# Attention with a gated projection on one core: fourteen projection tiles begun in the last trip, and the last four heads' sums transposed on TensorE

## The chip, the core and the metric

One core of a Trainium2 chip runs the whole program. Its engines work beside each other and wait for one another through semaphores: TensorE (PE in the rows, with its weight loads as PEld), VectorE (DVE), ScalarE (ACT), GpSimd (POOL), and SyncE (SP), which here issues nearly all transfers. The metric is the device time of one execution in microseconds (us); lower is better.

## What is computed

```python
x = L0_attn_hidden_states                       # (2, 1024, 512) float32
xn = _layernorm(x, axis=-1)
# attention: 32 heads of 16, causal, with a linear position bias
q, k, v = split(xn @ w_attn + b_attn)
scores = einsum('bqhd,bkhd->bhqk', q, k) / 16 + slopes * (pos_k - pos_q)
attn = softmax(where(causal, scores, -inf))
s = einsum('bhqk,bkhd->bqhd', attn, v).reshape(2, 1024, 512) @ w_proj + b_proj
# a feed-forward layer with low-rank additions, as a gate
g = silu(xn @ kernel + bias + lora_terms)
out = x + s * g
```

The change concerns the last two lines: the division by the softmax sums, the projection with `w_proj`, and `x + s * g`.

## The kernel before, in words

A first stage (to about 172 us) normalises x, makes the gate g (kept in DRAM), and prepares the first queries, keys and values. Then come 4 trips of 4 steps. A trip handles 8 heads (128 of the 512 columns of the attention's output); step u of a trip handles 4 of these heads (u % 2) for one of the two batches (u // 2). A step has 12 units: 4 for the first 512 queries (chunk 0) and 8 for the second 512 (chunk 1). In a unit TensorE makes the scores of 4 heads against 128 keys in two pairs (L819 to L827), ScalarE takes their exponential (L1169), and TensorE multiplies by the values into one accumulator, `accp` (L843). Each head has 16 value columns interleaved with 16 columns of ones, so that `accp` holds outputs and softmax sums together. At a chunk's end VectorE copies `accp` to `raw` (L1403), and SP stores the outputs to `att` and the sums to DRAM (L505, L507).

Between these, in the same units, TensorE does work for later steps: the scores whose maxima VectorE finds (L782, L793; VectorE L1367), the queries and keys three steps ahead (L744), values (L759). In the last trip this work runs out: step 0 still has all of it, step 1 makes no queries and keys, step 2 only the maxima of its first six units, step 3 nothing. The function `fill` and the table `FILL` say at which unit each piece stands; every engine's instructions run in the order in which the code lists them.

Three banks `fillp` in PSUM are a ring for all of this extra work. `next_bank` takes the next one and waits for the reader of what it held.

The division is done per part (table `PARTS`): 8 heads of one batch. The sums go from DRAM to `sums_t` (SP, `sums_in`), VectorE takes reciprocals (`inverse`, L1480), SP stores them and reads them back spread over 16 rows per head (`store_inverses`, `inverses`), and VectorE multiplies (`normalise`, L1488). GpSimd then adds the value bias and splits the result in two float16 pieces (`pieces_of_part`, L1593 to L1599), which the projection reads from `att`. Only the last batch's last part is cut by chunk: the first chunk's round trip runs in step 3 and the second chunk's after it, and ScalarE and VectorE split those two themselves (L1193, L1514).

The projection of a tile of 128 tokens (16 tiles) is four parts k, one for each trip's 128 columns; a part is three 128x512 matmuls (L946). The part k = 3 needs the last trip's heads. Tiles 0 to 7 stand in units of steps 2 and 3 of the last trip (table `PROJ_AT`), tiles 8 to 15 behind the last step (`proj_late`). For each tile GpSimd or VectorE first makes x + g times the projection's bias (`add_projection_bias`, L404, L406); `proj_out` on VectorE then multiplies the projection by g (L1500) and adds (L1503), and SP stores the tile (`outputs`, L569).

Of the kernel before, what the change touches and what calls it, by code (L numbers as in the profile page):

```python
# [13 lines left out]
P = 128  # L14
# [57 lines left out]
def slots(t, at):  # L72
# [19 lines left out]
PARTS = [(dt, b, 0, CHUNKS) for dt in range(DTS) for b in range(BATCH)][:-1] + [(DTS - 1, BATCH - 1, c, 1) for c in range(CHUNKS)]  # L92
LAST = len(PARTS) - 1
LINKS = 3
# [4 lines left out]
INVERSE_LAST, NORMAL_LAST = 8, NU - 1  # L99
WP_AT = 12  # L100
EARLY = QT

PROJ_AT = {(2, 6): [(0, 0), (0, 1), (0, 2)], (2, 7): [(1, 0), (1, 1), (1, 2)], (2, 8): [(2, 0), (2, 1), (2, 2)],
# [3 lines left out]

# [62 lines left out]
def attention_and_gate(nc, x, w_qk, w_v, b_qk, b_v, w_proj, b_proj, gate, w_ffn, b_ffn, lora_a, lora_b,  # L170
                       lora_as, lora_bs, ident_d, ident16_d, identb_d, mask_d, maskb_d, alibi_d, pick_d, ones_d, out):
    ctx = ExitStack()
    with ctx:
# [60 lines left out]
        inv_t = sb("inv_t", [P, 2, 64], F32)  # L234

# [85 lines left out]
        s_op = sem("s_op")  # L321
        s_y = sem("s_y")
        s_gated = [sem(f"s_gated{i}") for i in range(2)]
        s_xb = [sem(f"s_xb{i}") for i in range(2)]
# [49 lines left out]
        gated = [t[:, :, :].rearrange("p k n -> p (k n)") for t in (wqk[1], wv)]  # L374
        sums = [sums_t[:, p % 2, 0:32 * part[3]] for p, part in enumerate(PARTS)]
        inv = [inv_t[:, p % 2, 0:32 * part[3]] for p, part in enumerate(PARTS)]

# [16 lines left out]
        def add_projection_bias(engine, who, i):  # L394

            nth = i % EARLY
            if nth == 0:
                engine.wait_ge(s_bp, 16)
            if nth % 4 == 0:
                engine.wait_ge(s_xg[i // 4], 32)  # L400
            to = xt[i // 4][:, i % 4, :]
            if nth:
                engine.wait_ge(s_xb[who], nth)
            engine.tensor_tensor(gated[who], gt[i // 4][:, i % 4, :], bfb[:, :], ALU.mult).then_inc(s_gated[who], 1)  # L404
            engine.wait_ge(s_gated[who], nth + 1)
            engine.tensor_tensor(to, to, gated[who], ALU.add).then_inc(s_xb[who], 1)  # L406
# [5 lines left out]
        max_banks, misc_banks, scale_banks, proj_banks, late_banks = [], [], [], [], []  # L412
# [6 lines left out]
        def _(sp):  # L419
# [131 lines left out]
            def inverses(p):  # L551

                sp.wait_ge(s_invst, 16 * (p + 1))
                dt, b, c, chunks = PARTS[p]
# [3 lines left out]
                src = inv_d[dt * DT_HEADS:(dt + 1) * DT_HEADS, b * SEQ + c * CH:b * SEQ + (c + chunks) * CH]  # L558
                sp.dma_start(invb[b][:, c * CH:(c + chunks) * CH],
                             bass.AP(tensor=src.tensor, offset=src.offset,  # L560
                                     ap=[[TOK, DT_HEADS], [0, HD], [1, chunks * CH]])).then_inc(s_invb, 16)
# [17 lines left out]
            def step(trip, u, last):  # L579
# [7 lines left out]
                if last and u == 2:  # L587
                    store_inverses(p)
                    inverses(p)
                    sp.wait_ge(s_v, vs.n)  # L590
                    load_four(gt, g_d, 1)
# [20 lines left out]
                if last and u == 2:  # L612
                    for i in range(2, 4):
                        load_four(xt, x, i)
                        load_four(gt, g_d, i)
                if last and u == 3:
                    sums_in(LAST - 1)
                    store_inverses(LAST - 1)
                    inverses(LAST - 1)
                    outputs(0, 4)  # L620
# [9 lines left out]
            sums_in(LAST)  # L630
            store_inverses(LAST)
            inverses(LAST)
            outputs(4, NT)
# [3 lines left out]
        def _(pe):  # L637
# [302 lines left out]
            projs = Tally()  # L940

            def proj_part(i, to, k):
                b, c = i // QT, i % QT // CT
                at = i % CT * P
                for wa, xa in PASSES:
                    m = pe.matmul(to[:, :], atp[:, k, b, c, xa, at:at + P], wpp[wa][:, k, :],  # L946
                                  start=(k == 0 and (wa, xa) == PASSES[0]),
                                  stop=(k == KT - 1 and (wa, xa) == PASSES[-1]))
                return m

            proj_at = {}

            def proj_early(i, k):

                if (i, k) == (0, 0):
                    pe.wait_ge(s_wpp, 1)
                    pe.wait_ge(s_athi, LAST - 3)
                    pe.wait_ge(s_atlo, LAST - 3)
                if (i, k) == (0, KT - 1):
                    pe.wait_ge(s_athi, LAST - 1)  # L960
                    pe.wait_ge(s_atlo, LAST - 1)
                if k == 0:
                    proj_at[i] = next_bank(proj_banks, s_y, projs)
                m = proj_part(i, proj_at[i], k)
# [731 lines left out]
```

## Time and profile before

| what | us |
|---|---|
| median of 3 runs | 715.84 |
| lowest and highest of them | 713.47, 717.29 |
| the profiled execution, whole | 713.83 |
| its span, first to last instruction | 711.8 |
| TensorE busy in the span | 647.1 (91%) |
| VectorE busy | 524.7 (74%) |
| ScalarE busy | 436.3 (61%) |
| GpSimd busy | 177.7 (25%) |

The profile shows one execution. Its whole time is 2.0 us more than its span, and 2.0 us less than the median. The busy shares are means over stages that differ: the text below goes by stretches of the last trip. The last trip begins at 555.84 us, where the copy of the accumulator ends the step before; its four steps and what follows them take the last 156 us of the span.

### The profile page before, as it was taken

The numbers are of one execution on the slowest core, as the hardware profiler recorded it, in microseconds if no ns is written. First come the engines' busy times: TensorE is split into PE (matmuls) and PEld (weight loads), VectorE is DVE, ScalarE is ACT, GpSimd is POOL, SyncE is SP. The second block draws the span as 40 slices with busy tenths as digits, with TensorE's granted clock in tenths as the row PEclk, the third lists the DMA queues.
The fourth block names the chain that finished last, engine by engine and source line by source line (L and its number), as shares of the span: only waits on it lengthen the run. The fifth ranks groups of instructions, "written<-read, shape, count | busy, mean of one in ns | idle before, by whom it ended". The sixth has DMA issues, their size and how long they took to land.

```text
span 711.8 us, 17605 instructions
## 1 busy us (share of the span) xinstructions
PE 647.1 (91%) x7385; PEld 325.2 (46%) x7385; DVE 524.7 (74%) x895; ACT 436.3 (61%) x582; POOL 177.7 (25%) x148
## 2 busy tenths in 40 slices
PE   2479989999989999999999999999999998899994
PEld 1257723334444545545454555545454452433341
DVE  6887046673887888788878878887887888765546
ACT  4683111114868777787878778787867777655720
POOL 3577000000262132014203201420330054026000
PEclk9999989999999999999999999999999999999998
DMA  8931331131020221113021111202141122047034
GB/s 318 280 99 47 103 76 46 71 110 60 10 85 12 72 63 41 41 53 92 10 73 50 48 47 45 90 19 74 46 168 38 39 81 76 12 100 245 10 100 178
DMA packets 48710, 57.43 MB, mean 81 GB/s; under 512 B 19632, under 2 KB 26040, under 8 KB 48376
## 3 DMA queue, kind: packets, MB, share of 16 engines
q1 hardware_dynamic: 46328, 52.12, 23.3%
q10 hardware_dynamic: 2304, 4.20, 1.6%
q8 instruction: 59, 0.97, 0.6%
q14 instruction: 19, 0.16, 0.1%
HBM read 29.09 MB, written 9.11 MB: 54 GB/s over the span
## 4 chain that ended last, share of the span: by engine, by line
PE 73%; DVE 13%; DMA 4%; issue 3%; SPq 2%; POOL 2%; ACT 2%; ACTq 0%; DVEq 0%
PE accp L843 17%; PE fillp L744 12%; PE fillp L782 10%; PE stp L819 9%; DVE tops L1367 8%; PE stp L902 6%; PE fillp L759 6%; PE fillp L946 3%; PE stp L827 2%; PE fillp L793 2%; PE stp L905 2%; POOL qks L1546 1%; DMA sc<-inv_d 1%; DMA sc<-raw 1%; SPq L479 1%
## 5 line engine op out<-in xcount | busy, mean ns | idle before, releaser
L1367 DVE TENSOR_REDUCE tops<-fillp 128x4 f32<-128x512 f32 x576 | 371.3, 686 | 125.0 <-PE fillp L782 86.7
L1169 ACT ACTIVATE probs<-stp,exp_scale 128x1024 f32<-128x1024 f32 (+3 forms) x384 | 329.9, 897 | 78.8 <-PE stp L827 60.2
L843 PE MATMUL accp<-probs,va 128*32 128x512 f32 (+3 forms) x1536 | 164.5, 500 | 3.2 <-DVE raw L1403 3.2
L819 PE MATMUL stp<-qks 53*128 53x512 f16 (+3 forms) x768 | 128.4, 330 | 3.5 <-ACT probs L1169 3.4
L782 PE MATMUL fillp<-qks 51*128 51x512 f16 (+3 forms) x832 | 120.0, 315 | 11.2 <-DVE tops L1367 10.7
L744 PE MATMUL fillp<-xs,wqks 128*128 128x256 f16 (+1 forms) x696 | 95.6, 288 | 5.3 <-POOL wqks L1554 5.3
L819 PEld LDWEIGHTS stp<-qks 53*128 53x128 f16 x768 | 37.8, 93 | 97.9 <-issue 60.6
L782 PEld LDWEIGHTS fillp<-qks 51*128 51x128 f16 x832 | 42.5, 93 | 78.1 <-DVE tops L1367 65.9
L744 PEld LDWEIGHTS fillp<-xs,wqks 128*128 128x128 f16 x696 | 64.0, 98 | 30.1 <-issue 12.2
L1535 POOL CAST pieces<-qk 128x512 f16<-128x512 f32 x32 | 19.6, 611 | 210.0 <-ACT qk L1073 210.0
L827 PE MATMUL stp<-maskb,identb 64*128 64x64 bf16 (+1 forms) x1024 | 63.9, 202 | 0.0
L793 PE MATMUL fillp<-identb,maskb 64*128 64x64 bf16 x1024 | 56.4, 189 | 0.0
L827 PEld LDWEIGHTS stp<-maskb,identb 64*128 64x128 bf16 x1024 | 48.8, 95 | 15.6
L1073 ACT ACTIVATE qk<-fillp,bqk,qk_back 128x256 f32<-128x256 f32 (+1 forms) x58 | 34.0, 586 | 35.5 <-PE fillp L744 22.3
L902 PE MATMUL stp<-att,xs 128*128 128x512 f16 x192 | 49.1, 396 | 4.2 <-DMA sc<-raw 4.2
L759 PE MATMUL fillp<-wvs,xs 128*128 128x128 f16 x768 | 48.1, 219 | 3.3 <-DVE tops L1367 3.3
L793 PEld LDWEIGHTS fillp<-identb,maskb 64*128 64x128 bf16 x1024 | 45.6, 95 | 10.6 <-issue 0.3
L1144 ACT ACTIVATE probs<-raw 128x512 f32<-128x512 f32 x16 | 10.1, 629 | 64.7 <-DVE raw L1413 64.7
L843 PEld LDWEIGHTS accp<-probs,va 128*32 128x32 f32 x1536 | 30.4, 108 | 42.3 <-issue 27.7
L759 PEld LDWEIGHTS fillp<-wvs,xs 128*128 128x128 f16 x768 | 43.1, 98 | 6.5 <-DVE tops L1367 5.2
L1554 POOL TENSOR_TENSOR wqks<-wqk,wqks 128x512 f16<-128x512 f32 x8 | 9.5, 1183 | 114.8 <-ACT wqks L1045 114.8
L1538 POOL TENSOR_TENSOR pieces<-qk,pieces 128x512 f16<-128x512 f32 x32 | 37.0, 1157 | 2.6
(147 smaller groups left out, 537.2 us busy)
## 6 DMA issues: line engine op xcount, KB each, us to landing
qks<-pieces SPq DMA_DIRECT2D x192, 64.0 KB
g_d<-probs ACTq DMA_DIRECT2D x16, 256.0 KB, 2.0
att<-raw SPq DMA_DIRECT2D x32, 128.0 KB
sc<-inv_d SPq DMA_DIRECT2D x7, 512.0 KB
probs<-in_L_attn_hidden_states SPq DMA_DIRECT2D x2, 1024.0 KB, 11.3
att<-w_qk SPq DMA_DIRECT2D x1, 2048.0 KB, 12.1
wqk<-w_qk SPq DMA_DIRECT2D x8, 256.0 KB, 3.0
xs<-g_d SPq DMA_DIRECT2D x2, 1024.0 KB, 8.9
```

The lines of the kernel that those rows point to most:

```text
L744: m = pe.matmul(bank[:, 0:n], wqks[g][:, wa, k, :], xs[:, xa, k, b * SEQ + lo:b * SEQ + lo + n], start=(k == 0 and (wa, xa) == PASSES[0]), ...
L759: m = pe.matmul(bank[:, t * P:(t + 1) * P], xs[:, xa, k, (b * QT + tt + t) * P:(b * QT + tt + t + 1) * P], wvs[:, wa, k, :], start=(k == 0 ...
L782: m = pe.matmul(to[half][:, at:at + w], q_of(u, half, ROWS_MAX, pair, t * P, (t + 1) * P), k_of(u, half, ROWS_MAX, pair, first * P, first ...
L793: m = pe.matmul(to[half][:, lo:lo + HALF], maskb[rows, e, :], identb[rows, e, e * HALF:(e + 1) * HALF], start=False, stop=(e == 1))
L819: m = pe.matmul(stp[pairs.n % 2][:, j, 0:w], k_of(u, j, ROWS_ALL, pair, kb * P, (kb + 1) * P), q_of(u, j, ROWS_ALL, pair, (c + 1) * CH - w ...
L827: m = pe.matmul(stp[pairs.n % 2][:, j, 0:own], identb[rows, e, :], maskb[rows, e, 0:own], start=False, stop=(e == 1))
L843: m = pe.matmul(accp[VC * h:VC * (h + 1), CH - w:CH], va[b][:, kb, g * HG + h, :], probs[(exps.n // 2 - 1) % 3][:, h, 0:w], start=(kb == 0 ...
L902: m = pe.matmul(ring[i % 4], xs[:, xa, k, i * P:(i + 1) * P], wfs[:, wa, k, :], start=(k == 0 and (wa, xa) == PASSES[0]), stop=False)
L1073: act.activation(qk[:, lo:lo + n], bank[:, 0:n], ACT.Identity, bias=bqk[g][:, 0:1], scale=qk_back[:, 0:1])\
L1169: act.activation(buf[:, 2 * pair:2 * pair + 2, 0:w], stp[i % 2][:, :, 0:w], ACT.Exp, scale=exp_scale[:, 0:1]).then_inc(s_exp, 1)
L1367: dve.tensor_reduce(tops[:, at:at + CT], bank[:, :].rearrange("p (s n) -> p s n", n=P), AX.X, ALU.max)\
L1538: pool.tensor_tensor(pieces[:, 1, part], qk[:, part], pieces[:, 0, part], ALU.subtract).then_inc(s_lo, 1)
```

## The change

- Tiles 0 to 13 are each cut in two sums. The first parts (k = 0, 1 for tiles 0 to 3; k = 0, 1, 2 for tiles 4 to 13) are made ahead and taken out of PSUM into one of five buffers (old weight tiles): by ScalarE for tiles 0 to 8, by VectorE, which adds the bias too, for tiles 9 to 13 (`part_out`). GpSimd multiplies by g and adds to x (`add_ahead`: three instructions a tile for tiles 0 to 8, two for the others, in place of two for tiles 0 to 7). The rest of a tile is made later in a bank of its own, and `proj_out` adds it. Tiles 14 and 15 stay whole.
- `PROJ_AT` begins in step 1 (tiles 0 to 3, 24 matmuls there), goes on in step 2 (75 matmuls where 51 stood) and step 3 (51 where 45 stood); 42 stand behind the last step where 96 stood.
- The last batch's last heads are cut differently. Chunk 0 of all 8 heads (`LAST`) goes its round trip in step 3 and through GpSimd. Of chunk 1, the four heads of step 2 (`ROUND_ODD`) go their round trip at the start of step 3; the four heads of step 3 take none: TensorE turns their sums into columns from `raw` (4 small float32 matmuls), VectorE takes reciprocals and repeats them 16 times, TensorE turns them back (4 more), VectorE multiplies.
- SP: gate tiles 4 to 7 load in step 1 where they loaded in step 2; 8 outputs are issued before step 3's last store where 4 were; the store of the last sums stays.
- GpSimd does the last addition of tiles 12 and 14.

```diff
-PARTS = [(dt, b, 0, CHUNKS) for dt in range(DTS) for b in range(BATCH)][:-1] + [(DTS - 1, BATCH - 1, c, 1) for c in range(CHUNKS)]
+PARTS = [(dt, b, 0, CHUNKS, DT_HEADS) for dt in range(DTS) for b in range(BATCH)][:-1]\
+    + [(DTS - 1, BATCH - 1, 1, 1, HG), (DTS - 1, BATCH - 1, 0, 1, DT_HEADS)]
...
+LAST_AT = {ROUND_ODD: (1, 5), LAST: (7, 10)}
...
+AHEAD, BY_ACT, BUFFERS = 14, 9, 5
+def split_at(i):
+    return KT - 2 if i < CT else KT - 1
...
+PROJ_AT = {(1, 0): firsts(0), (1, 2): firsts(1), (1, 4): firsts(2), (1, 6): firsts(3),
+           (2, 0): firsts(4), (2, 2): firsts(5), (2, 4): firsts(6), (2, 6): firsts(7), (2, 8): firsts(8),
...
             def outputs(lo, hi):
                 for i in range(lo, hi):
-                    sp.wait_ge(s_res, i + 1)
+                    pooled = sum(j <= i for j in END_POOL)
...
-            for half in range(2):
-                proj_late(half, range(KT - 1))
-                pe.wait_ge(s_endhi, half + 1)
-                pe.wait_ge(s_endlo, half + 1)
-                proj_late(half, [KT - 1])
+            split_parts(2 * DTS)
+            for i in (8, 9):
+                in_ring(i, KT - 1)
+            pe.wait_ge(s_acc_free, chunks.n + 1)
+            for t in range(CT):
+                m = pe.matmul(accp[:, t * HG:(t + 1) * HG], raw[CHUNKS - 1][:, t * P:(t + 1) * P], ident[:, 1:P:VC],
+                              start=True, stop=True)
+            m.then_inc(s_sel, 1)
+            in_ring(10, KT - 1)
...
+            pe.wait_ge(s_selinv, 2)
+            for t in range(CT):
+                m = pe.matmul(accp[HALF:P, t * P:(t + 1) * P], inv_rows[:, t, :], ident[:, :], start=True, stop=True)
+            m.then_inc(s_spread, 1)
+            all_of(*firsts(14), *firsts(15))
+            pe.wait_ge(s_endhi, 1)
+            pe.wait_ge(s_endlo, 1)
+            all_of((12, KT - 1))
+            in_ring(13, KT - 1)
+            all_of((14, KT - 1), (15, KT - 1))
...
+            def part_out(i):
+                act.wait_ge(s_ahead, i + 1)
+                if i >= BUFFERS:
+                    act.wait_ge(s_added, i + 1 - BUFFERS)
+                act.activation(ahead_t[i % BUFFERS], ahead_banks[i][:, :], ACT.Identity, scale=back_proj[:, 0:1])\
+                   .then_inc(s_part_act, 1)
...
             step(DTS - 1, u, True)
+            pieces_of_part(LAST)
+            for i in range(13, NT):
+                add_ahead(i)
+            for i in END_POOL:
+                pool.wait_ge(s_y, i + 1)
+                pool.tensor_tensor(tile_of(xt, i), tile_of(gt, i), tile_of(xt, i), ALU.add).then_inc(s_res_pool, 1)
```

What this moves on TensorE, in step 1 of the last trip, units 0 and 1: `stp<-qks` are scores, `stp<-maskb` their mask, `fillp<-qks` the scores for maxima, `accp<-probs` the product with the values, `fillp<-sc,att` the projection. Before:

```order
L782 MATMUL fillp<-qks 128x512 x2
L793 MATMUL fillp<-identb,maskb 128x64 x4
L819 MATMUL stp<-qks 128x384 x2
L827 MATMUL stp<-maskb,identb 128x64 x2
L827 MATMUL stp<-maskb,identb 128x128 x2
L819 MATMUL stp<-qks 128x384 x2
L827 MATMUL stp<-maskb,identb 128x64 x2
L827 MATMUL stp<-maskb,identb 128x128 x2
L782 MATMUL fillp<-qks 128x512 x2
L843 MATMUL accp<-probs,va 32x512 x4
```

The same place in the changed kernel:

```order
L809 MATMUL fillp<-qks 128x512 x2
L820 MATMUL fillp<-identb,maskb 128x64 x4
L846 MATMUL stp<-qks 128x384 x2
L854 MATMUL stp<-maskb,identb 128x64 x2
L854 MATMUL stp<-maskb,identb 128x128 x2
L976 MATMUL fillp<-sc,att 128x512 x6
L846 MATMUL stp<-qks 128x384 x2
L854 MATMUL stp<-maskb,identb 128x64 x2
L854 MATMUL stp<-maskb,identb 128x128 x2
L809 MATMUL fillp<-qks 128x512 x2
L870 MATMUL accp<-probs,va 32x512 x4
```

Six projection matmuls now stand between the two pairs of scores, which is where a step with queries and keys has twelve half-wide ones. Behind the last product of the last step (`accp<-probs`), with the banks numbered, TensorE had, before:

```order
L843 MATMUL accp<-probs2,va1 32x128 x4
L946 MATMUL fillp0<-sc2,att 128x512 x9
L946 MATMUL fillp1<-sc2,att 128x512 x9
L946 MATMUL fillp2<-sc2,att 128x512 x9
L946 MATMUL stp0<-sc2,att 128x512 x9
L946 MATMUL fillp0<-sc2,att 128x512 x3
L946 MATMUL fillp1<-sc2,att 128x512 x3
L946 MATMUL fillp2<-sc2,att 128x512 x3
L946 MATMUL stp0<-sc2,att 128x512 x12
L946 MATMUL stp1<-sc2,att 128x512 x18
L946 MATMUL accp<-sc2,att 128x512 x9
```

and has now (`accp<-ident,raw1` turns the sums, `accp<-ident,inv_rows` turns their reciprocals back):

```order
L870 MATMUL accp<-probs2,va1 32x128 x4
L976 MATMUL fillp2<-sc2,att 128x512 x3
L976 MATMUL fillp0<-sc2,att 128x512 x3
L1051 MATMUL accp<-ident,raw1 128x4 x4
L976 MATMUL fillp1<-sc2,att 128x512 x3
L976 MATMUL stp0<-sc2,att 128x512 x3
L1061 MATMUL accp<-ident,inv_rows 64x128 x4
L976 MATMUL stp0<-sc2,att 128x512 x9
L976 MATMUL stp1<-sc2,att 128x512 x12
L976 MATMUL fillp2<-sc2,att 128x512 x3
L976 MATMUL stp0<-sc2,att 128x512 x3
L976 MATMUL stp1<-sc2,att 128x512 x3
```

The long run of projection work there is replaced by short pieces, with the two groups of small matmuls among them. On VectorE, the end of the last step and what follows it: `raw<-accp` is the accumulator's copy, `inv_end` and `inv_rows` are the reciprocals. Now:

```order
L1553 SCALAR_TENSOR_TENSOR wqks<-fillp,back_proj,bfb 128x512
L1546 SCALAR_TENSOR_TENSOR sc<-att,scale,sc 128x512
L1458 COPY raw<-accp 128x512
L1560 SCALAR_TENSOR_TENSOR xs<-fillp,back_proj,xs 128x512
L1564 TENSOR_TENSOR xs<-xs 128x512
L1575 RECIPROCAL inv_end<-accp 128x16
L1577 COPY inv_rows<-inv_end 128x256
L1560 SCALAR_TENSOR_TENSOR xs<-fillp,back_proj,xs 128x512
L1564 TENSOR_TENSOR xs<-xs 128x512
L1581 SCALAR_TENSOR_TENSOR sc<-att,scale,accp 64x512
```

Before, a reciprocal of sums that had come through DRAM stood between the copy and the normalisation (L1488), and all eight late tiles behind them:

```order
L1488 SCALAR_TENSOR_TENSOR sc<-att,scale,sc 128x512
L1403 COPY raw<-accp 128x512
L1514 SCALAR_TENSOR_TENSOR att<-sc,bvs,att 128x512
L404 TENSOR_TENSOR wv<-qks,bfb 128x512
L406 TENSOR_TENSOR xs<-xs,wv 128x512
L1480 RECIPROCAL inv_t<-sums_t 128x32
L1488 SCALAR_TENSOR_TENSOR sc<-att,scale,sc 128x512
L1514 SCALAR_TENSOR_TENSOR att<-sc,bvs,att 128x512
L1500 SCALAR_TENSOR_TENSOR xs<-fillp,back_proj,xs 128x512
L1503 TENSOR_TENSOR xs<-xs 128x512
```

The tiles 8 to 10 now stand inside the division's chain, and the normalisation of chunk 0 (the L1546 row) stands behind the taking out of tile 13 (the L1553 row above it).

## Rows read from the trace of the kernel before

**Rows 1.** Chain that ended last, from 680 us: start us, us, what.

```profile
685.21 2.15 DMA sums_d<-raw
...
687.37 2.02 DMA sums_t<-sums_d
...
689.42 0.36 DVE inv_t L1480
...
689.80 1.82 DMA inv_d<-inv_t
...
691.64 4.28 DMA sc<-inv_d
```

**Rows 2.** Stretches of the last trip: length, PE, PEld, DVE, ACT, POOL busy us (x), PEclk, DMA.

```profile
555.84:569.80 13.96, 13.68 (x178) 6.28 (x176) 11.91 (x20) 10.46 (x15) 1.77 (x2) 1.00 0.07 24
555.84:587.37 31.53, 30.49 (x422) 15.42 (x419) 26.75 (x46) 23.45 (x33) 12.20 (x10) 1.00 0.18 56
587.37:617.34 29.97, 26.03 (x375) 12.15 (x373) 24.81 (x44) 21.20 (x29) 7.49 (x6) 1.00 0.15 46
617.34:632.16 14.82, 11.72 (x142) 4.21 (x142) 11.70 (x20) 9.25 (x12) 0.00 (x0) 0.88 0.30 68
632.16:652.83 20.67, 20.66 (x171) 7.77 (x168) 10.90 (x15) 10.06 (x14) 16.88 (x11) 1.00 0.67 214
652.83:664.24 11.41, 11.41 (x103) 4.33 (x100) 4.30 (x6) 6.25 (x9) 0.27 (x1) 1.00 0.21 77
664.24:680.50 16.26, 15.52 (x146) 4.94 (x142) 12.85 (x20) 13.31 (x15) 0.00 (x0) 1.00 0.07 18
680.50:711.80 31.30, 20.90 (x100) 9.32 (x96) 16.42 (x25) 1.44 (x2) 0.00 (x0) 0.90 0.45 154
```

**Rows 3.** TensorE in time: start, length, line, tiles, shapes, count, idle before.

```profile
92.41 2.72 PE L902 MATMUL stp<-att,xs 128*128 128x512 f16 x6 [4.21 <-DMA sc<-raw]
...
627.53 1.94 PE L843 MATMUL accp<-probs,va 128*32 128x512 f32 x8 [0.80 <-DVE raw L1403]
...
632.47 2.12 PE L946 MATMUL fillp<-sc,att 128*128 128x512 f16 x9
```

**Rows 4.** VectorE in time, while GpSimd adds tiles too.

```profile
645.65 1.60 DVE L1503 TENSOR_TENSOR sc<-sc 128x512 f32<-128x512 f32 x1
...
647.95 0.98 DVE L1503 TENSOR_TENSOR sc<-sc 128x512 f32<-128x512 f32 x1
```

**Rows 5.** GpSimd in time, in the same stretch.

```profile
645.43 1.27 POOL L406 TENSOR_TENSOR qks<-qks,wqk 128x512 f32<-128x512 f32 x1
646.79 1.60 POOL L404 TENSOR_TENSOR wqk<-xs,bfb 128x512 f32<-128x512 f32 x1
```

**Rows 6.** Groups by line, shapes apart: busy us, mean ns of one, idle before and releaser.

```profile
L1593 POOL TENSOR_SCALAR sc<-sc,bvs 128x1024 f32<-128x1024 f32 x7 | 19.9, 2846 | 64.7 <-DVE sc L1488 64.7
L1535 POOL CAST pieces<-qk 128x512 f16<-128x512 f32 x32 | 19.6, 611 | 210.0 <-ACT qk L1073 210.0
L1538 POOL TENSOR_TENSOR pieces<-qk,pieces 128x512 f16<-128x512 f32 x32 | 37.0, 1157 | 2.6
L1193 ACT ACTIVATE att<-sc,bvs 128x512 f16<-128x512 f32 x2 | 1.4, 721 | 15.9 <-DVE sc L1488 15.9
L1500 DVE SCALAR_TENSOR_TENSOR xs<-fillp,back_proj,xs 128x512 f32<-128x512 f32 x7 | 5.2, 748 | 8.2 <-PE fillp L946 8.2
L1503 DVE TENSOR_TENSOR xs<-qks,xs 128x512 f32<-128x512 f32 x4 | 2.8, 692 | 0.1
```

**Rows 7.** Two groups of four float32 matmuls early in the program, in time.

```profile
66.14 0.60 PE L687 MATMUL stp<-ident,small 128*32 128x128 f32 x4
66.67 0.43 PE L691 MATMUL stp<-ident,raw 32*128 32x32 f32 x4
```

**Rows 8.** SP's issues of outputs, in time.

```profile
679.22 2.19 SPq L569 DMA_DIRECT2D out<-sc  x4
...
699.64 10.05 SPq L569 DMA_DIRECT2D out<-xs  x8
```

More of the change, by code:

```diff
@@ L321, in attention_and_gate @@
         s_op = sem("s_op")
+        s_ahead = sem("s_ahead")
+        s_part_act = sem("s_part_act")
+        s_part_dve = sem("s_part_dve")
+        s_steps = sem("s_steps")
+        s_added = sem("s_added")
+        s_res_pool = sem("s_res_pool")
+        s_sel = sem("s_sel")
+        s_selinv = sem("s_selinv")
+        s_spread = sem("s_spread")
         s_y = sem("s_y")
-        s_gated = [sem(f"s_gated{i}") for i in range(2)]
-        s_xb = [sem(f"s_xb{i}") for i in range(2)]
         s_res = sem("s_res")
@@ L589, in step @@
                     inverses(p)
-                    sp.wait_ge(s_v, vs.n)
-                    load_four(gt, g_d, 1)
+                if last and u == 3:
+                    sums_in(ROUND_ODD)
+                    store_inverses(ROUND_ODD)
+                    inverses(ROUND_ODD)
                 if trip == DTS - 2 and u == 3:
@@ L615, in step @@
                         load_four(gt, g_d, i)
+                if last and u == 1:
+                    sp.wait_ge(s_v, vs.n)
+                    load_four(gt, g_d, 1)
                 if last and u == 3:
[L617 to L620, printed above, removed]
+                    sums_in(LAST)
+                    store_inverses(LAST)
+                    inverses(LAST)
+                    outputs(0, QT)
                 early_loads(trip + (u + 1) // STEPS, (u + 1) % STEPS)
@@ L938, in fill, with projected @@
                     neg_part(trip, not plan.far)
-            projs = Tally()
-            def proj_part(i, to, k):
+            def projected(i, k):
+                ahead = i < AHEAD and k < split_at(i)
+                to = (ahead_banks if ahead else last_banks)[i]
                 b, c = i // QT, i % QT // CT
                 at = i % CT * P
+                first = split_at(i) if i < AHEAD and not ahead else 0
+                last = split_at(i) - 1 if ahead else KT - 1
                 for wa, xa in PASSES:
@@ L946, in proj_part @@
                     m = pe.matmul(to[:, :], atp[:, k, b, c, xa, at:at + P], wpp[wa][:, k, :],
[L947 to L953, printed above, removed]
+                                  start=(k == first and (wa, xa) == PASSES[0]),
+                                  stop=(k == last and (wa, xa) == PASSES[-1]))
@@ L1176, in step @@
                             empty(trip, u, n, plan)
+                        if pair == 0 and last and n:
+                            for i, k in PROJ_AT.get((u, n - 1), ()):
+                                if i < BY_ACT and k == split_at(i) - 1:
+                                    part_out(i)
                     used.add()
@@ L1465, in step @@
                         normalise(p)
-                    if last and u == 3 and n == INVERSE_LAST:
-                        inverse(LAST - 1)
                     if last:
@@ L1471, in step @@
                                 proj_out(i)
-                    if last and u == 3 and CT <= n < NU - 1:
-                        add_bias(1, EARLY + n - CT)
-                    if last and u == 3 and n == NORMAL_LAST:
-                        normalise(LAST - 1)
+                            if k == split_at(i) - 1 and i >= BY_ACT:
+                                part_out(i)
+                    if last and u == 3:
+                        for p, (first, second) in LAST_AT.items():
+                            if n == first:
+                                inverse(p)
+                            if n == second:
+                                normalise(p)
                 acc_out(trip, 1)
@@ L1618, in step @@
                     split_proj()
+                if last and u == 2:
+                    add_ahead(4)
                 if part_before(trip, u) is not None:
                     pieces_of_part(part_before(trip, u))
-                if last and u == 1:
-                    for i in range(CT):
-                        add_projection_bias(pool, 0, i)
-                if last and u == 2:
-                    for i in range(CT, EARLY):
-                        add_projection_bias(pool, 0, i)
+                if last and u:
+                    for i in ((0, 1, 2, 3), (5, 6, 7, 8), (9, 10, 11, 12))[u - 1]:
+                        add_ahead(i)
             for trip in range(DTS - 1):
```

209 lines of the change are left out of this document (125 added, 84 removed), and 3 rows, old and new, of the table PROJ_AT.

## The prediction

> **What bounds the kernel now.** I read the chain of work that ended last first, from 680 us on. There the reader is to see a round trip through DRAM and no engine: the last chunk's sums go out (2.15 us), come back (2.02), become reciprocals (0.36), go out (1.82) and come back spread over rows (4.28), 10.6 us in a line [rows 1]. Behind it stand eight late tiles on VectorE, each a multiplication and an addition, 0.75 + 0.69 = 1.44 us [rows 6], and the last transfer: SP's last issue ends at 709.69 [rows 8], 2.1 us before the span ends. Then I read the stretches of the last trip [rows 2]. From the last product of attention at 680.5 to the end are 31.3 us. TensorE has 20.9 us of work there, hidden under the round trip. In the steps before it TensorE is the bound in two stretches (20.66 of 20.67 us and 11.41 of 11.41 busy) and not in two others: 26.03 of 29.97 us in step 1, and 11.72 of 14.82 in the first six units of step 2, where it waits for VectorE's maxima and runs at a mean granted clock of 0.88.
>
> So the change takes work and a round trip out of the 31.3 us and puts TensorE work where it partly idles. The sum is what the steps grow, less what the end shrinks.
>
> **Step 1: 24 more matmuls.** A projection matmul is 2.12 / 9 = 0.235 us [rows 3], so they are 5.6 us of TensorE time. Step 0 shows what such a step costs: it holds twelve half-wide matmuls at the same four units, as much work in columns, read out by ScalarE in the same way, and takes 31.53 us against 29.97 [rows 2]. That is +1.6. Bounds: 0, if all of it fell in the 3.9 idle us, and 5.6, if none did. I take 1.6, the nearest row.
>
> **Step 2, first six units: 27 more.** The same units of step 0 take 13.96 us with 18 such matmuls' worth; nine more at 0.235 make 16.1, against 14.82 now: +1.3. The low clock there (eight products in 1.94 us [rows 3]) should go, as TensorE no longer pauses. Bounds 0 and 27 x 0.235 = 6.3.
>
> **Step 2, last six units.** 48 matmuls where 51 stood: -0.7. Unit 7 loses its nine and becomes ScalarE's, which also takes out tile 7 there: +0.4, an estimate from the 0.72 us of such an instruction [rows 6] half hidden. VectorE finishes tiles 0 to 5 before it copies the accumulator, where it finished four. Its additions meet GpSimd: 0.98 to 1.60 us instead of 0.69 [rows 4, 6], so with two to six of them late the copy, and the first product of step 3 behind it, waits 0 to 1.8 us. I take 0.9. Together +0.6.
>
> **Step 3.** 21 matmuls where 27 stood in the first four units, all TensorE's: -1.4. In the other eight 30 for 18: +2.8, less the 0.7 us that TensorE idles there (15.52 of 16.26 [rows 2]): +2.1. The two round trips here have room: reciprocals of chunk 0 are asked for at unit 7 and used at unit 10. On SP the eight outputs are issued at 0.55 us each (2.19 for four [rows 8]), before the last store, which comes later still. Together +0.7.
>
> The steps grow by 1.6 + 1.3 + 0.6 + 0.7 = 4.2 us; the last product ends at about 684.7.
>
> **The end.** TensorE first waits for GpSimd's pieces of chunk 0. VectorE multiplies chunk 0 only behind tile 13's taking out, two instructions of 0.75. Then GpSimd works on 512 columns: half of 2.85, 0.61 and 1.16 [rows 6], so 3.2. With some 0.4 for the handing over that is 5.1 us from the last part of tile 13. TensorE has about 1.3 us left from that point (a pair of scores and the two narrowest products; eight wide ones are half of 1.94 us at full clock [rows 3]). So it waits 3.8 us. Queued behind that wait: all of tiles 8 to 13, the turning of the sums, and VectorE and SP after them.
>
> Then the chain on VectorE: part of tile 8 (0.7), tile 8 (1.44), reciprocals (0.36), their spreading (0.4, an estimate from 0.69 for twice as much), tile 9 (1.44), the multiplication (0.75), tile 10 (1.44), the low piece (0.75), tile 11 (1.44), tile 12 without addition (0.75), tile 13 (1.44), tile 14 (0.75): 11.7 us. The two turnings by TensorE, some 0.6 us each by the nearest groups (0.43 and 0.60 for four [rows 7]), and ScalarE's high piece (0.72 [rows 6]) lie beside tiles 8 to 10. TensorE's own list of 42 matmuls (9.9 us) and the turnings (1.2) makes 11.1 and is nearly as long. Last, GpSimd's addition of tile 14 (1.27 [rows 5]), two issues (1.1) and the 2.1 us to the end: 4.5. The end is 3.8 + 11.7 + 4.5 = 20.0 us where it was 31.3: -11.3.
>
> Two costs come on top. GpSimd works on tiles 13 to 15 during this chain, six instructions, and meets five of VectorE's that read two SBUF tensors (the additions of tiles 8 to 11, the low piece). At 0.29 to 0.91 us each [rows 4, 6] that is 0 (if they miss each other) to 4.5; I take 1.4, as a good part falls while VectorE waits for TensorE. And the 3.8 us pause: after an idle of 4.21 us TensorE's next six matmuls took 2.72 us where 1.41 is usual, 1.3 more [rows 3]. Bounds 0 and 2.6 (twelve such); I take 0.9, as VectorE's chain hides some. The Trainium skill (TensorE: Matmul & The Clock Gate, Why this matters for your kernels) warns of idle gaps between bursts of matmuls, since the engine then falls to 1.2 GHz. The row of the 4.21 us agrees; by the rule this cost is certain, and the sum would be some 1 us worse.
>
> **The sum:** 4.2 - 11.3 + 1.4 + 0.9 = -4.8 us against the profiled execution's 713.83, so 709.0. That execution lies 2.0 under the median of 715.84; on the median it would be 711.0. I forecast between the two: 710.0.
>
> **Rivals.**
> 1. *The covers hold.* VectorE and GpSimd miss each other (-1.4, and -0.9 at the copy) and the clock stays up (-0.9): -8.0, so 706.8. For it: VectorE idles half of the end stretch (16.42 busy of 31.3 [rows 2]). Against: GpSimd gets 43 instructions on tiles where it had 16, some of them in that chain.
> 2. *A wait on GpSimd takes the place of the wait on DRAM.* The five meetings cost the upper row's 0.91 each (4.5 in place of 1.4) and the copy in step 2 waits 1.8: +4.0, so -0.8 and 714.0. For it: 1.60 us beside 0.69. The Trainium skill (SBUF — State Buffer, SBUF: two separate sides) says that VectorE with two SBUF inputs and GpSimd lock each other out of a shared port for a whole instruction. By that rule a meeting can cost a GpSimd instruction of 1.27, and the sum would be +0.2, about the time before. The rows show 0.29 and 0.91, less than that.
> 3. *Slower.* The ring of three banks is the mechanism: in steps 1 and 2 a projection bank is held until ScalarE, which first finishes an exponential, has read it, and the maxima need the other two. If TensorE then hides none of the 24 and 27 matmuls, they cost 11.9 us instead of 2.9: +9.0, so +4.2 and 719.0. It is slower than before from 7.7 us shown. For it: in these stretches TensorE already waits for the maxima. Against: step 0 has the same pattern and hides three quarters.
>
> **How the numbers follow.** A measurement of this kernel tells 0.5% (3.6 us) from no change. Forecast 0.44 (0.31 faster by more than that, 0.13 within), rival 1 0.28 (all faster), rival 2 0.18 (0.02 faster, 0.16 within), rival 3 0.10 (0.08 slower, 0.02 within). So faster 0.61, same 0.31, slower 0.08. The range leaves out half of rival 1's better end and rival 3: 704.5 to 715.5.
>
> **What would show it.** In the changed trace: step 1 about 31.5 us long, step 2's first six units about 16, the last product near 684.7, then a TensorE pause of nearly 4 us that ends with GpSimd, tile 14 multiplied some 12 to 14 us after that, and the end 4.5 us later. If the pause is missing, the end gains up to 3.8 more; if step 1 takes 34 us or more, rival 3 is at work; if VectorE's additions at the end take 1.2 us and more throughout, rival 2.

## The result and the profile after

The changed kernel takes 712.26 us in the median of 20 runs, the kernel before 714.04 in 20 runs beside it: a ratio of 0.9968, 95% interval 0.9954 to 0.9982, or some 2 us less. That is inside the predicted range of 704.5 to 715.5, within 0.5% of no change, and less than half of the 4.8 us forecast. The profiled execution took 712.73 us with a span of 710.6.

The stretches of the last trip in the changed kernel, cut at the same points as [rows 2] (columns: length, then busy us of PE, PEld, DVE, ACT, POOL with instruction counts, PEclk, DMA share, GB/s):

```profile
588.19:619.67 31.48, 30.82 (x398) 13.69 (x397) 25.78 (x44) 23.87 (x32) 15.27 (x12) 1.00 0.20 69
619.67:635.88 16.21, 15.57 (x171) 5.85 (x171) 11.89 (x20) 10.93 (x15) 3.81 (x3) 1.00 0.22 65
635.88:656.00 20.12, 19.96 (x167) 7.57 (x164) 11.92 (x16) 11.58 (x16) 16.79 (x11) 1.00 0.60 209
656.00:667.80 11.80, 10.19 (x97) 3.77 (x94) 8.53 (x11) 6.24 (x9) 9.17 (x7) 1.00 0.07 25
667.80:686.34 18.54, 18.54 (x158) 5.82 (x154) 6.02 (x8) 13.57 (x15) 8.29 (x7) 1.00 0.41 145
686.34:710.60 24.26, 14.51 (x62) 7.09 (x58) 14.78 (x20) 0.72 (x1) 14.14 (x11) 0.79 0.25 93
```

Step 1 is 1.5 us longer than before, step 2's first six units 1.4 longer and now at the full clock, the last six 0.55 shorter, step 3 0.4 and 2.3 longer: +5.0 in all. The last stretch, from the last product to the end, went from 31.3 to 24.3: -7.0. The difference of -2.0 agrees with the medians. (The two spans, 711.8 and 710.6, differ by 1.2 only, since this execution came to step 1 0.8 us later, at 588.19 for 587.37, ahead of anything that the change moves.) The forecast had +4.2 and -9.0. The clock of that last stretch is the column to look at: 0.79, where it was 0.90.

TensorE in time there (start, length, line, operation, tiles, shapes, count, idle before; the float32 turnings, L1051 and L1061, count twice in this view, so that x8 is four of them):

```profile
685.34 1.06 PE L870 MATMUL accp<-probs,va 128*32 128x256 f32 x16
690.28 2.67 PE L976 MATMUL fillp<-sc,att 128*128 128x512 f16 x6 [3.88 <-issue]
692.75 1.70 PE L1051 MATMUL accp<-ident,raw 128*128 128x4 f32 x8
694.31 1.44 PE L976 MATMUL fillp<-sc,att 128*128 128x512 f16 x3
695.54 1.49 PE L976 MATMUL stp<-sc,att 128*128 128x512 f16 x3
696.96 1.19 PE L1061 MATMUL accp<-ident,inv_rows 128*64 128x128 f32 x8
698.08 4.71 PE L976 MATMUL stp<-sc,att 128*128 128x512 f16 x21
```

The pause of 3.88 us is there, as forecast. Behind it every group is slow, at about 0.45 us a wide matmul, until the 21 matmuls at 698.08 go at 0.224 again. Six matmuls that take 1.45 us at full clock took 2.67. The granted clock shows the same: 0.50, the lower of the two levels (1.2 of 2.4 GHz), and then 1.00.

```profile
690.70:697.00 6.30, 6.30 (x21) 3.15 (x19) 4.00 (x6) 0.00 (x0) 6.14 (x5) 0.50 0.12 43
698.08:704.00 5.92, 5.92 (x29) 2.71 (x29) 5.38 (x8) 0.72 (x1) 0.97 (x2) 1.00 0.34 130
```

VectorE in the same stretch:

```profile
686.53 0.68 DVE L1458 COPY raw<-accp 128x512 f32<-128x512 f32 x1
691.71 0.75 DVE L1560 SCALAR_TENSOR_TENSOR xs<-fillp,back_proj,xs 128x512 f32<-128x512 f32 x1 [4.50 <-PE fillp L976]
692.50 0.80 DVE L1564 TENSOR_TENSOR xs<-xs 128x512 f32<-128x512 f32 x1
694.49 0.26 DVE L1575 RECIPROCAL inv_end<-accp 128x16 f32<-128x16 f32 x1 [1.19 <-PE accp L1051]
694.78 1.13 DVE L1577 COPY inv_rows<-inv_end 128x256 f32<-128x256 f32 x1
...
696.61 0.98 DVE L1564 TENSOR_TENSOR xs<-xs 128x512 f32<-128x512 f32 x1
698.19 0.75 DVE L1581 SCALAR_TENSOR_TENSOR sc<-att,scale,accp 64x512 f32<-64x512 f32 x1 [0.60 <-PE accp L1061]
...
702.82 0.75 DVE L1560 SCALAR_TENSOR_TENSOR qks<-stp,back_proj,qks 128x512 f32<-128x512 f32 x1 [0.33 <-PE stp L976]
...
704.27 1.20 DVE L1564 TENSOR_TENSOR xs<-qks,xs 128x512 f32<-128x512 f32 x1
705.39 1.40 DVE L1560 SCALAR_TENSOR_TENSOR qks<-stp,back_proj,qks 128x512 f32<-128x512 f32 x2
```

Here VectorE waits for TensorE four times after the pause has ended: until 691.71 for tile 8, then 1.19, 0.60 and 0.33 us. Its own additions are only partly long (0.80, 0.98, 1.20 beside GpSimd; 0.69 alone).

GpSimd, which ends the pause at 690.28, works on chunk 0's pieces (L1662 to L1668), then on tile 13:

```profile
686.71 1.56 POOL L1662 TENSOR_SCALAR sc<-sc,bvs 128x512 f32<-128x512 f32 x1 [3.14 <-DVE sc L1546]
...
689.03 1.15 POOL L1668 TENSOR_TENSOR att<-sc,att 128x512 f16<-128x512 f32 x1
690.14 1.26 POOL L1690 TENSOR_TENSOR wqks<-wqks,qks 128x512 f32<-128x512 f32 x1
```

At the start of step 3 TensorE waits 1.61 us for the copy of the accumulator, and VectorE comes to that copy late, as it finishes tiles 4 and 5 first:

```profile
659.79 0.64 PE L870 MATMUL accp<-probs,va 128*32 128x512 f32 x4 [1.61 <-DVE raw L1458]
```

```profile
654.71 0.98 DVE L1564 TENSOR_TENSOR sc<-sc 128x512 f32<-128x512 f32 x1
...
658.07 0.98 DVE L1564 TENSOR_TENSOR qks<-xs,qks 128x512 f32<-128x512 f32 x1
658.97 0.68 DVE L1458 COPY raw<-accp 128x512 f32<-128x512 f32 x1
```

### The profile page after: what moved, and what is told of

It is laid out like the page before. It is cut to its first block, busy times and chain, and to the rows that moved or that the text cites. A ratio compares the mean times of both kernels' runs of the same rounds, so it can differ in the third digit from the quotient of the medians.

```text
span 710.6 us, 17674 instructions
## 1 busy us (share of the span) xinstructions
PE 651.2 (92%) x7401; PEld 326.4 (46%) x7401; DVE 522.6 (74%) x884; ACT 441.5 (62%) x590; POOL 217.7 (31%) x178
## 4 chain that ended last, share of the span: by engine, by line
PE 76%; DVE 11%; DMA 3%; issue 2%; SPq 2%; POOL 2%; ACT 2%; ACTq 0%; DVEq 0%
PE accp L870 17%; PE fillp L771 12%; PE fillp L809 10%; PE stp L846 9%; DVE tops L1422 7%; PE stp L929 6%; PE fillp L786 6%; PE fillp L976 5%; PE stp L854 3%; PE fillp L820 2%; PE stp L932 2%; POOL qks L1612 1%; DMA sc<-raw 1%; SPq L500 1%; PE stp L727 1%
## 5 line engine op out<-in xcount | busy, mean ns | idle before, releaser
L976 PE MATMUL fillp<-sc,att 128*128 128x512 f16 x162 | 41.3, 394 | 4.0 <-issue 3.9
## 6 DMA issues: line engine op xcount, KB each, us to landing
probs<-in_L_attn_hidden_states SPq DMA_DIRECT2D x2, 1024.0 KB, 11.7
```

## The experiments

The end took 24.3 us where 22.3 were forecast, and the steps grew by 5.0 where 4.2 were. For the 2.0 us at the end two causes were in question. *Clock*: TensorE, slow behind its pause, sets the end. *GpSimd*: its instructions on tiles 13 to 15 hold VectorE's additions. A third question was the pause itself. Ratios are to the kernel before, timed beside each group of runs.

**The changed kernel again**, as the base of the first three.

> The changed kernel beside the one before, on the chip that the next three use. Both theories (the low clock behind TensorE's pause, or GpSimd's work beside VectorE, as the reason why the end is 2 us longer than summed) expect what was measured: about 0.997 of the time before, a pause of 3.9 us behind the last product, and the first six projection matmuls after it in 2.67 us.

Measured: 712.94 us, ratio 0.9974 (0.9959 to 0.9988). Its trace shows the same pause, 3.88 us, and the same slow groups behind it, the first six matmuls in 2.72 us. But here the low clock lasted longer, past 698:

```profile
689.87:698.00 8.13, 8.13 (x27) 4.70 (x28) 4.48 (x6) 0.00 (x0) 7.89 (x6) 0.50 0.09 33
```

From the start of the last copy to the end it is 711.0 - 686.11 = 24.89 us in this trace and 710.6 - 686.53 = 24.07 in the first. VectorE's waits for TensorE behind the pause are 0.77, 1.24, 1.36 and 0.32 us, 3.7 in all, where the first trace has 2.85 (counted as in the table below).

**Work in the pause.** Sixteen matmuls into a bank that nobody reads, between the last product and the wait; all else as it is.

```diff
+            pe.wait_ge(s_exp, 2 + pairs.n)
+            for _ in range(16):
+                pe.matmul(ring[3], atp[:, 0, 1, 1, 0, 0:P], wpp[0][:, 0, :], start=True, stop=True)
             split_parts(2 * DTS)
```

> Sixteen matmuls that nobody reads (3.8 us) stand in the pause behind the last product; the wait for GpSimd's pieces is as it was. Theory of the clock: the matmuls behind the pause run at full clock, six in 1.41 us in place of 2.67 and the two turnings of sums in half their time, and the end comes 1.5 to 2.5 us earlier. Theory of GpSimd's work: what stretches VectorE's chain is still there, and the time moves by less than 0.5 us.

Measured: 710.39 us, ratio 0.9936 (0.9915 to 0.9957), 2.6 us under the changed kernel. TensorE in time:

```profile
686.54 3.63 PE L1048 MATMUL stp<-sc,att 128*128 128x512 f16 x16
690.48 1.45 PE L976 MATMUL fillp<-sc,att 128*128 128x512 f16 x6 [0.32 <-issue]
691.77 0.95 PE L1054 MATMUL accp<-ident,raw 128*128 128x4 f32 x8
692.59 0.81 PE L976 MATMUL fillp<-sc,att 128*128 128x512 f16 x3
693.23 0.81 PE L976 MATMUL stp<-sc,att 128*128 128x512 f16 x3
694.83 1.09 PE L1064 MATMUL accp<-ident,inv_rows 128*64 128x128 f32 x8 [0.79 <-DVE inv_rows L1580]
```

The wait for GpSimd ends at the same point (690.48 for 690.28), and behind it the same five groups take 1.45 + 0.95 + 0.81 + 0.81 + 1.09 = 5.11 us in place of 8.49. The granted clock from 690.48 to 697 is 1.00, where it was 0.50. Useless work made the kernel faster, so the clock is a cause. From the last copy to the end it is 709.3 - 686.73 = 22.57 us, 1.5 less than in the first trace of the changed kernel and 2.3 less than in the second. VectorE in the same run shows what comes out from under it:

```profile
692.12 1.39 DVE L1567 TENSOR_TENSOR xs<-xs 128x512 f32<-128x512 f32 x1
...
693.70 1.07 DVE L1580 COPY inv_rows<-inv_end 128x256 f32<-128x256 f32 x1
...
695.47 1.05 DVE L1567 TENSOR_TENSOR xs<-xs 128x512 f32<-128x512 f32 x1
...
698.12 1.42 DVE L1567 TENSOR_TENSOR xs<-xs 128x512 f32<-128x512 f32 x1
```

VectorE now waits 0.15 us for TensorE in place of 2.85, and the additions of tiles 8 to 10 and the copy all meet GpSimd: 1.39, 1.05 and 1.42 us, and 1.07.

**The pause taken away.** Chunk 0 is multiplied by its reciprocals one unit earlier, ahead of tile 13's taking out instead of behind it.

```diff
-LAST_AT = {ROUND_ODD: (1, 5), LAST: (7, 10)}
+LAST_AT = {ROUND_ODD: (1, 5), LAST: (7, 9)}
```

> VectorE multiplies chunk 0 at unit 9 of step 3, ahead of tile 13's taking out, in place of unit 10. The round trip was asked for 1.85 + 4.7 us before that, so it has just come back. GpSimd's pieces then end 2 to 3 us earlier and the pause shrinks from 3.9 to about 1 us. Theory of the clock and the pause together: the clock stays up or falls later, and the end comes 3 to 5 us earlier. If the pause alone counted: 2 to 3 us. If VectorE now waits for the round trip at unit 9, tile 13 is late and at most 1 us is gained.

Measured: 708.00 us, ratio 0.9910 (0.9887 to 0.9934), 4.9 us under the changed kernel. TensorE and GpSimd in time:

```profile
687.46 1.46 PE L976 MATMUL fillp<-sc,att 128*128 128x512 f16 x6 [1.05 <-issue]
```

```profile
683.88 1.56 POOL L1662 TENSOR_SCALAR sc<-sc,bvs 128x512 f32<-128x512 f32 x1
```

GpSimd begins 2.8 us sooner, the pause shrinks from 3.88 to 1.05 us, and the clock stays up. From the end of the pause to tile 14's multiplication it is 14.3 us, as in the run with the filled pause, where the changed kernel needs 15.8.

**Real work in the pause.** The 18 matmuls of tiles 14 and 15 that wait for nothing are moved ahead of the wait.

```diff
+            pe.wait_ge(s_exp, 2 + pairs.n)
+            for i, bank in zip((11, 14, 15, 12), ring):
+                last_banks[i] = bank
+            all_of(*firsts(14), *firsts(15))
             split_parts(2 * DTS)
...
-            pe.wait_ge(s_exp, 2 + pairs.n)
-            for i, bank in zip((11, 14, 15, 12), ring):
-                last_banks[i] = bank
...
-            all_of(*firsts(14), *firsts(15))
             pe.wait_ge(s_endhi, 1)
```

> The 18 matmuls of tiles 14 and 15 (4.2 us) stand in the pause, ahead of the wait for GpSimd, and no longer between the sums' turning and the last parts. Theory of the clock: as with idle matmuls in the pause 1.5 to 2.5 us earlier, and up to 1 us more since TensorE's list behind the pause is shorter. Theory of GpSimd's work: less than 1 us.

Measured: 710.79 us, ratio 0.9943 (0.9920 to 0.9966), 2.2 us under the changed kernel. TensorE in time:

```profile
687.44 1.46 PE L976 MATMUL fillp<-sc,att 128*128 128x512 f16 x6
...
697.29 1.44 PE L976 MATMUL stp<-sc,att 128*128 128x512 f16 x3 [4.42 <-DVE att L1586]
...
699.81 2.77 PE L976 MATMUL stp<-sc,att 128*128 128x512 f16 x6
```

The first pause is covered, but the work is missed later: TensorE idles 4.42 us before the low piece (the second float16 half of the last heads' outputs, from VectorE) and runs the last tiles slowly. The low clock moved; part of the gain came all the same.

**The copy first.** At the end of step 2 VectorE copies the accumulator before it finishes tiles 4 and 5.

```diff
-                    if last:
+                    if last and (u, n) != (2, NU - 1):
                         for i, k in PROJ_AT.get((u, n), ()):
...
                 acc_out(trip, 1)
+                if last and u == 2:
+                    for i, k in PROJ_AT[u, NU - 1]:
+                        proj_out(i)
```

> At the end of step 2 VectorE copies the accumulator before it finishes tiles 4 and 5, in place of after. Theory: the 1.61 us that the first product of step 3 waits for that copy are on the path, so the kernel is 1.2 to 1.6 us faster than the changed one (0.995 of the time before). Rival: the wait only moves (tiles 4 to 7 are then late, and TensorE waits for a bank of the ring, or the sums' round trip is late), and less than 0.5 us is gained.

Measured: 711.17 us, ratio 0.9961 (0.9941 to 0.9981), against 0.9968 and 0.9974 of the changed kernel: less than expected, and the intervals overlap. In time, TensorE and then VectorE:

```profile
656.79 0.82 PE L976 MATMUL fillp<-sc,att 128*128 128x512 f16 x3 [0.37 <-DVE xs L1563]
```

```profile
655.39 0.69 DVE L1458 COPY raw<-accp 128x512 f32<-128x512 f32 x1 [0.44 <-PE accp L870]
```

The wait of 1.61 us is gone and one of 0.37 for a bank has come. From the copy that ends step 0 to the one that ends step 3 it is 684.64 - 587.45 = 97.19 us, where the changed kernel's second trace has 686.11 - 587.76 = 98.35: 1.2 less. So that wait was worth 1.2 us in the trace, and the medians show 0.5 to 0.9.

**Sums by DRAM again.** The last four heads' sums take the old round trip (out, reciprocal, out, back); the projection stays cut as in the change.

```diff
+PARTS.append((DTS - 1, BATCH - 1, 1, 1, HG))
...
-            dve.reciprocal(inv_end[:, :], accp[:, 0:CT * HG]).then_inc(s_selinv, 1)
+            inverse(END)
...
-            dve.wait_ge(s_spread, 1)
+            normalise(END)
```

> The last four heads' sums go through DRAM as in the kernel before, all else as in the changed kernel. Theory: the turning on TensorE waits behind the 3.9 us pause and runs at the low clock, so that it ends 12 us after the accumulator's copy, as late as the round trip of 10.6 us and its waits would; the time is that of the changed kernel within 0.7 us. Rival: the sums on chip are what the end gained from; then it is 3 us slower or more.

Measured: 712.67 us, ratio 0.9978 (0.9959 to 0.9997): the same as the changed kernel. VectorE in time waits for the transfer, not for TensorE:

```profile
696.67 0.75 DVE L1545 SCALAR_TENSOR_TENSOR sc<-att,scale,sc 64x512 f32<-64x512 f32 x1 [4.29 <-DMA sc<-inv_d]
```

From the end of the last copy to the end of the last division it is 697.42 - 684.61 = 12.8 us here and 698.94 - 687.21 = 11.7 in the changed kernel. Behind the pause, the sums on chip were hardly quicker than those through DRAM.

**Sums by DRAM, pause taken away.** Both edits together.

```diff
+PARTS.append((DTS - 1, BATCH - 1, 1, 1, HG))
...
+LAST_AT = {ROUND_ODD: (1, 5), LAST: (7, 9)}
```

> As the run before, with chunk 0 multiplied at unit 9. Theory: without the pause the round trip is what the end waits for, so this gains little (0 to 1.5 us) over the changed kernel, and is 3 us or more slower than the same with the sums on chip (708.0 beside 714.9 before). Rival: the round trip is hidden by tiles 8 to 10 either way, and this is as fast as that within 1 us.

Measured: 712.32 us, ratio 0.9978 (0.9954 to 1.0001), where the sums on chip give 0.9910. TensorE in time:

```profile
700.64 1.44 PE L984 MATMUL stp<-sc,att 128*128 128x512 f16 x3 [7.64 <-DVE att L1578]
```

Now the round trip is what ends last, and TensorE waits 7.64 us for what comes of it, then runs these three matmuls in 1.44 us, at the low clock again. So the on-chip sums are worth about 5 us, but only once the pause is gone: the same division then takes 694.28 - 687.17 = 7.1 us (early division, last copy to last division).

**GpSimd made small.** Its instructions on tiles 13 to 15 work on 8 of 512 columns; the other columns of these tiles lack what GpSimd would add to x.

```diff
-                t, g, to = ahead_t[i % BUFFERS], tile_of(gt, i), tile_of(xt, i)
+                w = 8 if i >= 13 else HID
+                t, g, to = ahead_t[i % BUFFERS][:, 0:w], tile_of(gt, i)[:, 0:w], tile_of(xt, i)[:, 0:w]
```

> GpSimd's six instructions on tiles 13 to 15 behind the last step work on 8 columns in place of 512 (the sums of these tiles are left out so far). Theory of the clock: VectorE's additions at the end take 0.69 us again, but they mostly lie beside the slow matmuls; 0.5 to 1 us is gained. Theory of GpSimd's work: 2 us or more.

Measured: 712.88 us, ratio 0.9981 (0.9960 to 1.0003): no gain. VectorE in time:

```profile
691.15 0.69 DVE L1564 TENSOR_TENSOR xs<-xs 128x512 f32<-128x512 f32 x1
...
693.44 0.29 DVE L1577 COPY inv_rows<-inv_end 128x256 f32<-128x256 f32 x1
...
697.48 0.75 DVE L1581 SCALAR_TENSOR_TENSOR sc<-att,scale,accp 64x512 f32<-64x512 f32 x1 [2.36 <-PE accp L1061]
```

The additions are back at 0.69 us and the copy at 0.29, but VectorE only waits longer for the slow TensorE: 2.36 us where it waited 0.60 and, in the trace whose low clock lasted as long as here, 1.36. In the changed kernel GpSimd's meetings lie under TensorE's low clock. The GpSimd theory falls as the cause of the miss, and so does the smaller gain of 0.5 to 1 that the clock theory gave it.

**Step 1 made light.** Only 8 of its 24 projection matmuls are made (one of three passes; the sums of tiles 0 to 3 lack the rest).

```diff
-                for wa, xa in PASSES:
+                passes = PASSES[:1] if i < CT and ahead else PASSES
+                for wa, xa in passes:
```

> The 24 projection matmuls of step 1 are cut to 8: tiles 0 to 3 keep one of three matmuls per part, so that part of their sums is left out. Theory: step 1 takes 31.5 us in the changed kernel because of TensorE's work between the maxima; with 16 fewer (3.8 us of work) it falls by 0.5 to 1.2 us, to 30.3 to 31, and the whole by as much. Rival: what step 1 pays is the bank of the ring and ScalarE's reading, not the matmuls; then it stays at 31.5.

Measured: 712.14 us, ratio 0.9960 (0.9940 to 0.9979). Step 1 in its trace, in the columns of the stretches above:

```profile
590.21:621.08 30.87, 28.27 (x378) 12.74 (x379) 25.51 (x44) 23.57 (x32) 15.27 (x12) 1.00 0.21 70
```

Sixteen matmuls fewer, 3.8 us of TensorE at 0.235, make step 1 0.61 us shorter than the changed kernel's 31.48. So five sixths of them are hidden. At that price all 24 would cost 0.9 of the 1.5 us by which the change lengthens step 1; the banks of the ring and ScalarE's reading, which this run keeps, may be the rest, but no run shows it.

**Pause and copy together**: the early division and the copy first, in one kernel.

```diff
-LAST_AT = {ROUND_ODD: (1, 5), LAST: (7, 10)}
+LAST_AT = {ROUND_ODD: (1, 5), LAST: (7, 9)}
...
-                    if last:
+                    if last and (u, n) != (2, NU - 1):
...
                 acc_out(trip, 1)
+                if last and u == 2:
+                    for i, k in PROJ_AT[u, NU - 1]:
+                        proj_out(i)
```

> Chunk 0 multiplied at unit 9 and the accumulator copied first, both as above. Theory: the two are at different places of the path and add up: 0.991 from the one, 0.9 us from the other, so 0.990 of the time before (707.4 where before is 714.9).

Measured: 707.09 us, ratio 0.9885 (0.9859 to 0.9911): as expected, the two add up.

**Tiles 14 and 15 prepared early too**: as the last, and GpSimd makes x + g times bias of tiles 14 and 15 in step 3, counted by a semaphore of their own, so that nothing but tile 13 is left for the end.

```diff
-                    for i in ((0, 1, 2, 3), (5, 6, 7, 8), (9, 10, 11, 12))[u - 1]:
+                    for i in ((0, 1, 2, 3), (5, 6, 7, 8), (9, 14, 10, 15, 11, 12))[u - 1]:
...
-            for i in range(13, NT):
-                add_ahead(i)
+            add_ahead(13)
```

> As the run before, and GpSimd prepares tiles 14 and 15 within step 3, where it idles 2 to 4 us between tiles, so that behind the last step it has tile 13 alone. Theory: with no pause VectorE's chain is the path, and its additions of tiles 9 to 11 and the copy that spreads the reciprocals then take 0.7 and 0.4 us in place of 1.0 to 1.4; 1 to 2 us faster than the run before, 0.988. Rival: TensorE's list of 42 matmuls and turnings is as long, and less than 0.7 us is gained.

Measured: 704.76 us, ratio 0.9860 (0.9833 to 0.9887), the fastest of all and better than both kernels. VectorE in time:

```profile
691.25 0.29 DVE L1581 COPY inv_rows<-inv_end 128x256 f32<-128x256 f32 x1
...
692.24 0.69 DVE L1568 TENSOR_TENSOR xs<-xs 128x512 f32<-128x512 f32 x1
```

With the clock up, GpSimd's meetings do count: from the last copy to the end it is 705.1 - 687.05 = 18.05 us, where the run before it has 705.1 - 685.27 = 19.83. (The spans of the two traces are equal, 705.1, since this execution came to the last trip 1.78 us later, ahead of what the edit touches.) Four of the six instructions whose shrinking was worth nothing behind the pause are worth 1.8 us here in the trace and 2.3 in the medians, though the intervals of the two overlap.

## Why the prediction was half right

Each term of the sum against the changed kernel's trace, in us:

| step | forecast | measured |
|---|---|---|
| Step 1: 24 more matmuls | +1.6 | 31.48 - 29.97 = +1.5 |
| Step 2, first six units | +1.3 | 16.21 - 14.82 = +1.4 |
| Step 2, last six units, without the copy | -0.3 | 20.12 - 20.67 = -0.55 |
| the wait for the copy | +0.9 | +1.6 |
| Step 3 | +0.7 | -1.2 + 2.3 = +1.1 |
| pause on GpSimd | 3.8 | 690.28 - 686.34 = 3.9 |
| chain on VectorE | 11.7 | 11.2 (15.8 less the next two) |
| meetings with GpSimd | 1.4 | 0.11 + 0.84 + 0.29 + 0.51 = 1.75 |
| clock after the pause | 0.9 | 0.73 + 1.19 + 0.60 + 0.33 = 2.85 |
| from tile 14 to the end | 4.5 | 710.60 - 706.09 = 4.5 |

The meetings are what VectorE's instructions took over 0.69 (additions) and over 0.29 (the copy to `inv_rows`), up to tile 13. The clock's line is what VectorE waited for TensorE from 690.28 on, less the 0.7 us that the chain already had for tile 8's part.

- **Steps 1 and 2.** The nearest row, step 0, was the right price for what TensorE hides: 51 more matmuls, 11.9 us of work, cost 2.9. Rival 3 is out; the light step 1 shows the hiding in itself, though not where all of the 1.5 us go. The low clock of step 2 [rows 3] did go.
- **The wait for the copy** was named and under-sized: 1.6 us, close to the bound of 1.8. All six additions ahead of that copy were long, 0.98 to 1.80 us where 0.69 is the time without GpSimd.
- **The pause** was right to 0.1 us, with its cause: VectorE multiplies chunk 0 behind tile 13's taking out. The early division shows it.
- **The step that failed is the clock after the pause, +0.9.** I had its mechanism from the row after the 4.21 us idle [rows 3], but took 0.9 "as VectorE's chain hides some". It hid little: the first things that chain needs (tile 8's part, the turned sums, the spread reciprocals) are what TensorE makes at the low clock. The path was another one too: in the trace the chain that ended last runs on TensorE without a break from 690.28 to 703.45, and not on VectorE as summed. My upper bound of 2.6 counted twelve projection matmuls, which did lose 1.22 + 0.63 + 0.68 = 2.5 us by the filled pause's rows, and left out the float32 turnings, which lost another 0.85. These I had also priced too low at full clock, 0.6 us each: the rows that I took [rows 7] are four `transpose` instructions each, which stand once in the trace, and the turnings are four `matmul` instructions, which stand twice and took 0.95 and 1.09 us with the pause filled. Together the low clock cost 3.4 us of TensorE time, 2.85 of waits on VectorE, and of the whole 1.5 or 2.3 us by the two traces of the changed kernel and 2.6 by the medians: with the pause filled, the waits fall from 2.85 to 0.15 us and the meetings grow from 1.75 to 3.1. The Trainium skill (TensorE: Matmul & The Clock Gate, Why this matters for your kernels) warns of exactly such idle gaps between bursts; the 0.79 of the last stretch agrees. I had written that by this rule the cost is certain, and gave that too little weight.
- **The meetings** came near the forecast, 1.75 for 1.4, by luck. Of the five that I named, the additions of tiles 8 to 11 and the low piece, only two took place, for 0.11 + 0.29 = 0.40 us. The other 1.35 came from two that I had not counted: the copy that spreads the reciprocals (0.84) and tile 13's addition beside GpSimd's own addition of tile 12 (0.51). Nor are they an addend: they and the clock overlap. The small GpSimd shows that nothing is gained by removing them alone, and the filled pause that without the low clock they grow to 0.70 + 0.78 + 0.36 + 0.73 + 0.51 = 3.1. Rival 2 had one half of its price nearly right, the copy in step 2 (1.6 for 1.8), and the other wrong (1.75 for 4.5).
- **The 4.5 us from tile 14 to the end** came out by other pieces than I had added up. Not GpSimd's addition of tile 14 and two issues ended last, but tile 15's multiplication and addition on VectorE, to 708.02; SP's last issue ended at 708.37, 2.2 us before the end. That the sums agree is luck.
- **Rival 1** fell with the clock; the last version, with no clock loss and few meetings, lies below its 706.8, but it also has 2.8 us less of the pause and no wait for the copy.

So the change did take the round trip off the end, and gave most of it back: 5.0 us in the steps, 3.9 in a pause, and the low clock behind it. The sums on chip, one of its two parts, brought nothing that the medians show as it stood (the same time with DRAM) and about 5 us once one number in a table was changed.

What stays open: where the other 0.6 us of step 1 go, and how long the low clock usually lasts behind the pause. In the second trace of the changed kernel it lasts some 1.5 us longer than in the first, an estimated 0.8 us of TensorE's work, and by as much the two gains of the filled pause differ, 1.5 and 2.3; two traces are too few to say which is usual, since the 20 executions of the changed kernel lie between 709.66 and 715.30.

## What to carry to other kernels

Price a pause of TensorE twice: its own length, and the slow matmuls behind it, all kinds of them, with who waits for the first results. Where a wait for another engine can't be removed, see whether TensorE has work that may stand ahead of it; but follow that work to where it is taken from. And a cost that lies under a longer one shows nothing when it is removed alone: after each removal, ask again what is late.

## What the runs showed of the hardware

- Sixteen matmuls whose result nobody reads, put in a pause of 3.88 us, made the kernel 2.6 us faster; a pause of 1.05 us left the clock up (six matmuls in 1.46 us), one of 3.88 or 4.42 did not (2.67; 2.77).
- Small float32 matmuls suffer as well: four of 128x4 took 1.70 us behind the pause, 0.95 at full clock. Each float32 `matmul` stands twice in the trace, each float32 `transpose` [rows 7] once.
- A plain copy of 128x256 float32 from SBUF to SBUF on VectorE took 0.29 us alone and 1.07 to 1.13 while GpSimd worked, the largest ratio of all. The products read from PSUM (L1560) stayed at 0.74 to 0.75 beside GpSimd. An addition of two SBUF tensors rose from 0.69 to between 0.80 and 1.80 in the changed kernel's first trace. The Trainium skill (SBUF — State Buffer, SBUF: two separate sides) tells of an exclusive lock for a whole instruction. That agrees with the traces in that none of these additions lost more than one GpSimd instruction of 1.26 us: those at the end lost 0.1 to 0.7, the one of 1.80 in step 2 lost 1.11.
